# Scaled 16-bit parts of x1 and of the expert and router weights in a GRU, attention and mixture-of-experts kernel

### What does this kernel compute?

```python
z = sigmoid(xzt + h @ U_z + vz); r = sigmoid(xrt + h @ U_r + vr)
hh = tanh(xht + r * h @ U + vh);  h = (1.0 - z) * h + z * hh          # 64 steps
scores = where(causal, Q @ K.T / 8, -inf);  x1 = x + softmax(scores) @ V @ W_o
w = softmax((cond * x1).sum(-1) / 16, axis=batch);  t = x1 * w[..., None]
p = softmax(t @ W_router.T + b_router);  top-2 of p kept, the rest zero
out = x1 + sum_e p[e] * (t @ W_experts[e].T + b_experts[e])
```

### Which lines change?

Expert weights, router columns, condition columns and x1 are scaled by powers of two (found from their ranges; for x1 a bound from the range of the input and of W_v and W_o) and split into two float16 parts instead of two fp32r parts. x1 is split once, straight from the transposes' banks, by ScalarE (high) and VectorE (low); GpSimd's subtractions go. Routing multiplies 10 columns a tile (8 experts, 2 own condition columns) in 16-bit parts instead of 72 in fp32. The causal mask is written into the score bank by a bf16 matmul, VectorE's addition goes, and ScalarE reads the scores from the bank; probabilities have two buffers. The range and scale operations of the expert weights and of the input run in the scan; the update gate's bank is seeded by ScalarE instead of VectorE. Lines with "..." stand for left-out parts; the split of W_o, the folding of the scales into the coefficients and the bank numbers are left out as well.

```diff
-        we_hi = sb("we_hi", [P, KC, E * D], F32R)
-        we_lo = sb("we_lo", [P, KC, E * D], F32R)
+        we_hi = sb("we_hi", [P, KC, E * D], F16)
+        we_lo = sb("we_lo", [P, KC, E * D], F16)
...
-        x1T = sb("x1T", [P, KC * T * B])
+        x1h = sb("x1h", [P, KC * T * B], F16)
+        x1l = sb("x1l", [P, KC * T * B], F16)
-        scores = sb("scores", [P, TG, P])
-        probs = sb("probs", [P, TG, P])
+        probs = sb("probs", [P, 2, TG, P])
...
-            def expert_high(i, k):
+            def expert_high(i):
-                act.wait_ge(s_we_stage, i * 16 + 16)
+                act.wait_ge(s_we_scale, i + 1)
                 hi, _ = expert_piece(i)
-                act.copy(hi[:, k], we_stage[:, k]).then_inc(s_we_hi, 1)
+                act.activation(hi, we_stage[:], ACT.Copy, scale=we_scale[:]).then_inc(s_we_hi, 1)
+            def update_seed(parity):
+                act.copy(update_bank(parity),
+                         v_term[:, Z_GATE].unsqueeze(1).to_broadcast([P, GS, KC, B])).then_inc(s_seed_z, 1)
...
+                    if s == 2 * GS - 1:
+                        expert_high(i)
                     if s % GS == 1 and not last_round:
                         input_high(i, parity)
+                        if not (first_round and parity == 0):
+                            update_seed(1 - parity)
...
+            def x1_high(g):
                 act.wait_ge(s_x1t, g + 1)
+                act.wait_ge(s_late_scale, 1)
                 for c in range(2):
-                    act.copy(x1T[:, bass.ds(g * (TG * D) + c * 2 * D, 2 * D)], banks[4 + c][:]).then_inc(s_x1ts, 1)
+                    act.activation(x1h[:, g * (TG * D) + c * 2 * D:g * (TG * D) + (c + 1) * 2 * D], banks[6 + c][:],
+                                   ACT.Copy, scale=late_scale[:, 0:1]).then_inc(s_x1h, 1)
...
             def attend(g, ahead=True, behind=True, exponents_ahead=True):
                 act.wait_ge(s_ot, g + 1)
                 act.copy(outT[:], banks[3][:]).then_inc(s_othi, 1)
-                if behind:
-                    x1_transposed(g - 1)
                 if ahead:
                     probs_transposed(g + 1)
+                if behind:
+                    x1_high(g - 1)
+                if ahead:
                     values(g + 1)
                 if exponents_ahead:
                     exponentials(g + 2)
...
+            def expert_range(i):
+                dve.wait_ge(s_we_stage, i * 16 + 16)
+                dve.tensor_reduce(we_range[:, 0:1], we_stage[:], mybir.AxisListType.XY, ALU.max,
+                                  apply_absolute_value=True).then_inc(s_we_range, 1)
...
+            def sequence_range(g):
+                dve.tensor_reduce(seq_range[:, bass.ds(g, 1)], group(g)[0].bitcast(F32), mybir.AxisListType.XY, ALU.max,
+                                  apply_absolute_value=True).then_inc(s_seq_range, 1)
...
-                    if s % GS == 0 and not (first_round and parity == 0) and not (last_round and parity == 1):
-                        seed(1 - parity)
...
+                    if s == GS:
+                        expert_range(i)
+                    if s == GS + 2:
+                        expert_exponent(i)   # a reduction of the spread range and one bit operation
+                        expert_scale(i)      # three more small operations
+                    if not first_round and GS // 2 <= s < GS:
+                        sequence_range(i * 2 + (s - GS // 2))
...
-            def softmax_front(g):
+            def row_maxima(g):
                 dve.wait_ge(s_s, g + 1)
-                wait_again(dve, s_probs, g)
-                dve.tensor_tensor(scores[:], banks[1][:].rearrange("p (j n) -> p j n", n=P),
-                                  mask[:].unsqueeze(1).to_broadcast([P, TG, P]), ALU.add).then_inc(s_masked, 1)
...
+            def x1_low(g):
+                for c in range(2):
+                    dve.wait_ge(s_x1h, g * 2 + (c + 1))
+                    own = slice(g * (TG * D) + c * 2 * D, g * (TG * D) + (c + 1) * 2 * D)
+                    dve.scalar_tensor_tensor(x1l[:, own], banks[6 + c][:], late_scale[:, 0:1], x1h[:, own], ALU.mult,
+                                             ALU.subtract).then_inc(s_x1l, 1)
...
+            def attend(g):
                 output_low(g)
-                if ahead:
-                    softmax_front(g + 2)
+                if g >= 1:
+                    x1_low(g - 1)
+                if g + 2 < NTG:
+                    row_maxima(g + 2)
                 residual(g)
...
+                    if s == GS + 2:
+                        pe.wait_ge(s_we_range, i * 4 + 1)
+                        pe.matmul(banks[7][:, 0:P], we_range[:, 0:1].to_broadcast([P, P]), ident[:],
+                                  start=True, stop=True).then_inc(s_we_spread, 1)
...
             def score(g):
+                pe.matmul(bank[:].rearrange("p (j n) -> p j n", n=P), ident_b[:],
+                          mask_b[:].unsqueeze(1).to_broadcast([P, TG, P]), start=True, stop=True)
                 for j in range(TG):
...
             def route(g):
-                        last = pe.matmul(banks[2][:, j * RQW:(j + 1) * RQW],
-                                         x1T[:, g * (TG * D) + j * D + k * P:g * (TG * D) + j * D + (k + 1) * P],
-                                         rq[:, k, :], start=(k == 0), stop=(k == KC - 1))
+                        x = slice(j * D + k * P, j * D + (k + 1) * P)
+                        for own, part in ((x1h, 0), (x1h, 1), (x1l, 0)):
+                            last = pe.matmul(banks[2][:, j * RQW:(j + 1) * RQW], own[:, x], rq_parts[:, part, k, j],
+                                             start=(n == 0), stop=(n == KC * SPLITS - 1))
+                            n += 1
...
+            keep_busy(8, banks[2])
             transpose_probs(0)
+            keep_busy(3, banks[2])
             attend(0, behind=False)
...
             def expert_pair(j, p, q):
-                pe.wait_ge(s_xl, j + 1)
...
-                    for x, w in ((xh, we_hi), (xh, we_lo), (xl, we_hi)):
-                        last = pe.matmul(banks[pair_banks[p][q]][:], x[:, p, k, :], w[:, k, cols], start=(n == 0),
+                    for x, w in ((x1h, we_hi), (x1h, we_lo), (x1l, we_hi)):
+                        last = pe.matmul(bank[:], x[:, bass.ds(j * D + k * P, P)], w[:, k, cols], start=(n == 0),
...
             g = NTG - 1
             weigh_values(g)
+            expert_pair(0, 0, 1)
             transpose_x1(g - 1)
-            expert_pair(0, 0, 1)
             expert_pair(0, 0, 2)
             project_out(g)
             route(g - 1)
             expert_pair(0, 0, 3)
+            expert_pair(1, 1, 0)
             transpose_x1(g)
-            expert_pair(1, 1, 0)
+            expert_pair(1, 1, 1)
             route(g)
-            expert_pair(1, 1, 1)
+            expert_pair(1, 1, 2)
+            pe.wait_ge(s_rqs, 2)
             exchange(s_half_max, 0)
-            expert_pair(1, 1, 2)
             exchange(s_tok_exp, 3)
```

More of the change, by code:

```diff
@@ L37 @@
 PAIRS = E // 2
-RQW = E + B
+OWN = 2
+RQW = E + OWN
+TOP = 14
 SHARE_STEPS = 4
@@ L69, in adaln_attn_ffn_kernel @@
         rank = sb("rank", [P, E])
+        ident_b = sb("ident_b", [P, P], BF16)
+        mask_b = sb("mask_b", [P, P], BF16)
+        ones = sb("ones", [P, 1])
         condT = sb("condT", [P, KC, B])
@@ L77, in adaln_attn_ffn_kernel @@
         wo_lo = sb("wo_lo", [2 * HD, D], F32R)
-        rq = sb("rq", [P, KC, RQW])
+        rq = sb("rq", [P, KC, E + B])
+        rq_parts = sb("rq_parts", [P, 2, KC, TILES, RQW], F16)
+        we_range = sb("we_range", [P, 4])
+        we_scale = sb("we_scale", [P, 1])
+        we_inverse = sb("we_inverse", [P, E])
+        seq_range = sb("seq_range", [P, NGROUP])
+        late_range = sb("late_range", [P, 4])
+        late_bits = sb("late_bits", [P, 3, 4])
+        late_scale = sb("late_scale", [P, 4])
+        late_inverse = sb("late_inverse", [P, 4])
+        route_inverse = sb("route_inverse", [P, 2])
+        wv_abs = sb("wv_abs", [P, KC, HD])
+        wo_abs = sb("wo_abs", [HD, D])
+        wv_sums = sb("wv_sums", [HD, 1])
         br = sb("br", [P, E])
@@ L197, in adaln_attn_ffn_kernel @@
         s_we_hi = sem("s_we_hi")
+        s_we_range = sem("s_we_range")
+        s_we_spread = sem("s_we_spread")
+        s_we_scale = sem("s_we_scale")
+        s_seq_range = sem("s_seq_range")
+        s_late_range = sem("s_late_range")
+        s_late_spread = sem("s_late_spread")
+        s_late_bits = sem("s_late_bits")
+        s_late_scale = sem("s_late_scale")
+        s_rq_hi = sem("s_rq_hi")
+        s_rq_parts = sem("s_rq_parts")
+        s_abs = sem("s_abs")
+        s_wv_sums = sem("s_wv_sums")
+        s_wv_sums_s = sem("s_wv_sums_s")
+        s_bound = sem("s_bound")
         s_we_split = sem("s_we_split")
@@ L244, in adaln_attn_ffn_kernel @@
         s_x1t = sem("s_x1t")
-        s_x1ts = sem("s_x1ts")
+        s_x1h = sem("s_x1h")
```

(227 more changed lines are left out.)

50 lines of the change are left out of this document (22 added, 28 removed).

### Where does the old version spend its time?

How to read it: one execution, slowest core, us unless ns; L and a number is a source line. 1 busy time by engine, 2 the same in 40 slices (tenths; PEclk the granted TensorE clock), 3 DMA queues, 4 the chain that set the end, 5 groups by cost and what they waited for, 6 DMA issues and landing times.

```text
span 491.5 us, 12088 instructions
## 1 busy us (share of the span) xinstructions
PE 467.9 (95%) x4113; PEld 404.0 (82%) x4113; DVE 326.2 (66%) x1182; ACT 187.7 (38%) x604; POOL 39.2 (8%) x69
## 2 busy tenths in 40 slices
PE   8899999999999999999789999969999999999996
PEld 4788988988989889896589998658888888888884
DVE  3867667667767676765466633896666666666665
ACT  3555555555555554545666633311111111111110
POOL 3000000000000000000000010341111111111110
PEclk9999999999999999999899999998999999999999
DMA  7281010010101010010200000010000000000000
GB/s 265 74 279 47 23 40 25 21 43 21 43 0 43 21 43 0 2 33 4 84 0 1 2 2 0 1 43 22 23 21 23 31 23 21 21 21 21 23 31 22
DMA packets 18232, 17.98 MB, mean 37 GB/s; under 512 B 2328, under 2 KB 17440, under 8 KB 18208
## 3 DMA queue, kind: packets, MB, share of 16 engines
q1 hardware_dynamic: 18208, 17.66, 11.2%
HBM read 13.33 MB, written 4.19 MB: 36 GB/s over the span
## 4 chain that ended last, share of the span: by engine, by line
PE 81%; DVE 8%; ACT 5%; issue 2%; POOL 2%; DMA 1%; SPq 0%; DVEq 0%; POOLq 0%; ACTq 0%
PE bank L1407 34%; PE bank L1167 14%; PE bank L1163 12%; PE bank L1172 8%; ACT reset L562 4%; DVE rh L845 3%; PE bank L1357 3%; PE bank L1347 2%; POOL xl L455 1%; PE bank L1307 1%; PE bank L1327 1%; DMA rows<-in_u 1%; PE bank L1420 1%; PE bank L1319 1%; PE bank L1121 1%
## 5 line engine op out<-in xcount | busy, mean ns | idle before, releaser
L1407 PE MATMUL bank<-we_hi,xh 128*128 128x512 f32 x256 | 103.1, 403 | 4.3 <-POOL xl L455 4.0
L1407 PE MATMUL bank<-we_lo,xh 128*128 128x512 f32 x256 | 101.9, 398 | 0.0
L1407 PE MATMUL bank<-we_hi,xl 128*128 128x512 f32 x256 | 101.7, 397 | 0.0
L1068 DVE SCALAR_TENSOR_TENSOR acc_b<-bank,coef,acc_b 128x256 f32<-128x256 f32 x120 | 56.9, 478 | 35.0 <-ACT acc_b L646 35.0
L1167 PEld LDWEIGHTS bank<-rh,u_cand 128*128 128x128 f32 x504 | 61.0, 191 | 18.6 <-DVE rh L845 18.6
L1167 PE MATMUL bank<-rh,u_cand 128*128 128x64 f32 x504 | 69.6, 281 | 5.9 <-DVE rh L845 1.7
L455 POOL TENSOR_TENSOR xl<-x1T,xh 128x256 fp32r<-128x256 f32 x32 | 29.0, 907 | 416.3 <-ACT xh L630 416.3
L1407 PEld LDWEIGHTS bank<-we_hi,xh 128*128 128x128 f32 x256 | 48.4, 189 | 16.4 <-POOL xl L455 4.4
L646 ACT COPY acc_b<-bank 128x256 f32<-128x256 f32 x32 | 11.7, 373 | 124.2 <-PE bank L1420 124.2
L1407 PEld LDWEIGHTS bank<-we_hi,xl 128*128 128x128 f32 x256 | 48.5, 190 | 11.7
L853 DVE SCALAR_TENSOR_TENSOR zc<-cand,update 128x64 f32<-128x64 f32 x126 | 28.0, 222 | 44.1 <-ACT cand L569 44.1
(11 more groups left out here) (175 smaller groups left out, 731.4 us busy)
## 6 DMA issues: line engine op xcount, KB each, us to landing
stage<-in_xT SPq DMA_DIRECT2D x16, 256.0 KB, 2.6
rows<-in_x SPq DMA_DIRECT2D x4, 1024.0 KB, 7.6
out<-acc_a SPq DMA_DIRECT2D x32, 128.0 KB, 1.7
we_stage<-in_weT SPq DMA_DIRECT2D x8, 256.0 KB, 2.9
rows<-in_c SPq DMA_DIRECT2D x1, 768.0 KB, 4.7
rows<-in_w SPq DMA_DIRECT2D x2, 384.0 KB, 6.6
rows<-in_u SPq DMA_DIRECT2D x1, 512.0 KB, 5.6
u_cand<-in_u SPq DMA_DIRECT2D x1, 256.0 KB, 7.1
```

Of the source, the lines that this page charges most:

```text
L1068: dve.scalar_tensor_tensor(odd_sum, pair[:, D:2 * D], coef[:, bass.ds(j * E + 2 * q + 1, 1)], odd_sum, ALU.mult, ALU.add).then_inc(s_pair_ ...
L1407: last = pe.matmul(banks[pair_banks[p][q]][:], x[:, p, k, :], w[:, k, cols], start=(n == 0), stop=(n == KC * SPLITS - 1))
```

### What were the times without the change?

| | before |
|---|---|
| median of 3 runs | 492.65 us (492.46 to 493.56) |
| the profiled execution's own time, and its span | 493.32 us, 491.5 us |
| TensorE busy, share of the span | 467.9 us, 95% |
| VectorE busy, share of the span | 326.2 us, 66% |
| ScalarE busy, share of the span | 187.7 us, 38% |
| GpSimd busy, share of the span | 39.2 us, 8% |
| mean granted clock of TensorE | 0.993 |

### What was expected?

The prediction took TensorE to set the pace through experts and nearly so through attention, alternating with ScalarE and VectorE in the scan. Its terms, 14 + 5 + 3 - 4 - 1 = 17 us, gave 475 us, range 469 to 481 us.

### What happened to the run time?

The kernel now needs 4.1% less time.

The changed kernel takes 473.31 us (median of 4 runs, 472.65 to 473.37) against 493.11 us before on the same chip: 0.959 of the time (95% interval 0.957 to 0.961), about 20 us less. The profiled execution has a span of 471.6 us; before it had 491.5 us, so 19.9 us are to be found in the two traces.

The account below looks back on a forecast made before the run.

Parts of the forecast that it names:

- the three gains: Forecast savings: 14 us in the expert matmuls, 5 us at GpSimd's hold-up of TensorE, about 3 us in attention.
- the two losses: Forecast costs: 4 us in the scan, about 1 us where routing follows another expert product.
- Expert matmuls: In the experts, 768 matmuls of 512 columns run like bf16 filler, 18 ns less each: 14 us, all on the path.
- The hold-up at GpSimd: Between 320 and 330 us, ending GpSimd's subtraction removes 3.5 us TensorE idle and about 1.7 us of lower clock: 5 us.
- Attention: In attention, 0.3 us gained of 0.7 a group, plus 1 us at the start for mask additions: about 3 us.
- VectorE's mask additions: At the start of attention, 1 us is counted as gained for the mask additions.
- VectorE's x1 split ahead of the row maxima: In attention, this split precedes row maxima and exponentials, expected to become the limit; 0.3 of 0.7 us a group counted.
- The scan: In the scan, scale operations overrun VectorE's idle time and TensorE gets a spread matmul: eight rounds at 0.5 us, 4 us lost.
- the small scale operations: In the scan, five a round, near 0.2 us each, overrun VectorE's 0.64 us idle time by about 0.4 us.
- the spread matmul: In the scan, an added TensorE matmul, counted with the scale operations' overrun in 0.5 us a round.
- Routing behind another expert product: Where routing now follows another expert product, about 1 us is lost.

### Why the prediction came out near the time

The forecast was 475 us, the sum of 14 and 5 and 3 us gained and 4 and 1 us lost, 17 us in all; 473.31 us was measured, about 20 us less than before. The main cause is the spacing of the expert matmuls: with the operands' type alone changed, the old kernel became 11.3 us faster. In the traces the three gains came to some 20 us instead of 22, and the two losses to 0.4 us net instead of 5. That these errors have opposite signs, and so partly cancel, is luck.

**Expert matmuls, forecast 14 us.** The forecast took the spacing of bf16 filler matmuls of the same shape, 215 ns, against 233 ns with fp32r operands. After the change a tile's 24 take 5.20 us, 217 ns each: 16.7 ns times 768 is 12.8 us. In the traces some 11.7 us of it reach the end: 9.74 from tile 5 to tile 31, 0.67 in the stretch ahead of these, 0.72 among the products in attention and at most 0.59 in the tail. So not quite all of it was on the path, as the forecast had it. With nothing but the operands' type changed, the old kernel took 482.0 us against 494.23 (11.3 us less by the ratio of the runs, interval 9.8 to 12.8). The Trainium skill's page "TensorE: Matmul & The Clock Gate" (section "Back-to-back issue gap") gives an isolated gap of N / 2.4 + 2.5 ns at the full clock, 216 ns for 512 columns. By that figure the trace agrees for 16-bit operands and lies 17 ns above it for fp32r; the same section's 131 ns for sustained streams is not seen in any stream of these runs, where the measured 217 ns decides. What in fp32r costs the 17 ns is open. The weight load is longer (about 190 ns against 98 in the page's groups), but either is shorter than the spacing. No kernel that mixes the two types was run.

**The hold-up at GpSimd, forecast 5 us.** The forecast had GpSimd's long subtraction leave TensorE idle, and its clock fall behind that. Without GpSimd's subtractions from tile 4 on, and with nothing else changed, the old kernel took 487.68 us, 6.6 us less. From the transpose of the first routing weights to the bias matmul of tile 5, the stretch in which the hold-up lay, it took 18.94 us before, 13.13 with the subtractions left out, and 12.46 in the changed kernel: 5.81 us for the hold-up and 0.67 for the spacing. The granted clock behind the hold-up, 0.83 in the window from 330 to 340 us before, was 1.00 in the changed kernel and in the old one without these subtractions. The timeline of GpSimd before shows one instruction of ordinary size with almost eight times the length of its neighbours:

```profile
318.86 0.74 POOL L455 TENSOR_TENSOR xl<-x1T,xh 128x256 fp32r<-128x256 f32 x1 [1.76 <-ACT xh L630]
324.68 5.78 POOL L455 TENSOR_TENSOR xl<-x1T,xh 128x256 fp32r<-128x256 f32 x1 [5.08 <-ACT xh L630]
336.20 0.74 POOL L455 TENSOR_TENSOR xl<-x1T,xh 128x256 fp32r<-128x256 f32 x1 [5.74 <-ACT xh L630]
```

The timeline of VectorE before shows what ran meanwhile:

```profile
322.79 0.88 DVE L1055 SCALAR_TENSOR_TENSOR acc_a<-kept_products,coef,rows 128x256 f32<-128x256 f32 x2
323.58 2.46 DVE L1055 SCALAR_TENSOR_TENSOR acc_a<-kept_products,coef,acc_a 128x256 f32<-128x256 f32 x6
325.95 3.25 DVE L1068 SCALAR_TENSOR_TENSOR acc_b<-kept_products,coef,acc_b 128x256 f32<-128x256 f32 x8
329.12 0.76 DVE L1076 TENSOR_TENSOR acc_a<-acc_a,acc_b 128x256 f32<-128x256 f32 x2
329.83 0.48 DVE L1055 SCALAR_TENSOR_TENSOR acc_a<-bank,coef,rows 128x256 f32<-128x256 f32 x1
```

From 322.79 to 329.83 us VectorE summed kept products, an unbroken row of operations with two large operands in SBUF. GpSimd's subtraction ended 0.63 us after the start of the first operation that reads a PSUM bank again. With 16-bit operands it began later within the same row of sums, took 5.09 us, and ended 0.56 us after that start. The Trainium skill's page "SBUF — State Buffer" (section "Who interferes with whom") says that a VectorE instruction with two SBUF inputs contends with a GpSimd instruction that reads SBUF, and that the one behind is blocked and not slowed. The trace agrees: 5.78 us beside such operations, 0.74 us beside sums that read a bank; by the times GpSimd stood still over the whole row of them, not over one. No run moved VectorE's sums away, so the blocking itself is argued from the times. That the subtraction held TensorE is shown by the run without it.

**Attention, forecast 3 us.** From the end of the scan to the end of the last group's routing products it took 67.56 us before and 64.06 after: 3.50 us less, of which 0.72 are the spacing of 30 expert matmuls in between, so 2.8 us. In the middle, each of four groups is 0.32 us shorter (6.41 us apart before, 6.09 after). In front of them, up to the point where group 3's probabilities and group 1's x1 are both transposed, it is 0.6 us shorter (24.44 before, 23.80 after). The forecast put that down to VectorE's mask additions, which are gone, and did not see TensorE's clock: before, TensorE was busy for 2.3 of the 5 us from 238 to 243 us, and from 243 to 246 us the granted clock was 0.50 (1.2 GHz). Four transposes in this stretch took 1.12 us, four later ones 0.44:

```profile
244.48 1.12 PE bank L1319 x4
...
251.90 0.44 PE bank L1319 x4
```

The changed kernel runs filler matmuls there, and its clock stayed at 1.00; no run took the filler out by itself, so its share is open. The forecast expected VectorE's x1 split ahead of the row maxima to become the limit, and it did. One group of the chain of waits after:

```profile
264.49 0.66 PE bank L1445 x4
265.15 0.89 PE bank L1475 x8
266.06 0.70 ACT x1h L660
266.78 1.41 DVE x1l L1003 x2
268.19 0.61 DVE row_max L993
268.82 0.18 DVE row_bias L996
269.02 1.51 ACT probs L648 x8
```

Before, the whole group was TensorE's. Now TensorE has 0.9 us less to do (routing 1.74 us to 0.60, less 0.22 for the mask matmul) and the group goes round by ScalarE and VectorE, which is why only 0.32 us of it arrive.

**The scan, forecast 4 us lost: the term that was too large.** It costs 1.84 us. The forecast let the small scale operations overrun VectorE's idle time by 0.4 us a round and added the spread matmul. The timeline of VectorE after, once a round, shows the overrun:

```profile
95.15 0.29 DVE L872 TENSOR_REDUCE we_range<-bank 128x1 f32<-128x128 f32 x1
95.47 0.15 DVE L874 TENSOR_SCALAR we_range<-we_range 128x1 int32<-128x1 int32 x1
95.66 0.15 DVE L880 TENSOR_SCALAR we_range<-we_range 128x1 int32<-128x1 int32 x1
95.84 0.15 DVE L883 TENSOR_SCALAR we_scale<-we_range 128x1 int32<-128x1 int32 x1
95.94 0.15 DVE L885 TENSOR_SCALAR we_inverse<-we_range 128x1 int32 x1
```

The five take from 95.15 to about 96.09 us, and the reset product comes 0.53 us after its sigmoid's start (95.53 to 96.06) where 0.35 is usual: 0.18 us late. That one step lasts 3.58 us, nearly all others 3.40 as before, and eight rounds of it make 1.4 us of the 1.84. The rest is a balance of single steps; the largest, near 214 us, is 0.6 us lost in three steps of the last round, in which the ranges for x1's scale are found. The step with the spread matmul lasts 3.40 us too, since TensorE waits for the reset product there in any case. So the term was mis-sized in both parts: the overrun was 0.18 us a round instead of 0.4, and the spread matmul cost nothing.

**Routing behind another expert product, forecast 1 us lost: the loss is there, but the net has the other sign.** The last group's routing products now start 2.21 us behind the transposes of its x1, before 1.40: 0.8 us lost, within the attention stretch above. TensorE waits 0.9 us for the low part of the last x1, and later 0.9 us for the token softmax, by its list of waits. But from the end of these products to the first routing weights the kernel became 1.43 us shorter (14.33 to 12.90), which the forecast did not have: that stretch ends with VectorE's routing chain, and the chain no longer runs through GpSimd's subtraction (1.00 us in the chain before) and ScalarE's copies of kept products (1.45 us).

### What carries over to other kernels?

Read a matmul's price as the spacing in a stretch where matmuls follow one another without a wait, and take the price after a change of type from 16-bit matmuls of that shape in the same trace; here 215 ns became 217, within 1%. An instruction that once takes many times its usual length, on an engine that is nearly idle, is worth a look at what its neighbour does at that time. Work put into an idle gap costs only the part that sticks out of it (0.18 us of 0.9 here), and a gain on one engine arrives only as far as the next engine lets it (0.32 us of 0.9 in a group of attention).

### What did the runs show of the hardware?

Two things were not expected. GpSimd's 128x256 subtraction took 5.78 us instead of 0.74 beside VectorE's sums of SBUF operands, and 5.09 instead of 0.67 us in 16 bits. The 24 routing matmuls of 10 columns in a group went by in 0.60 us, 25 ns each, although each loads its own 128x128 weights, and such a load is recorded with 95 ns.
